# Identity matmuls in front of TensorE's waits in the first and the last image

**Profiler page.** One profiled execution on the slowest core, in us unless ns is written; L12 is line 12 of the kernel. 1 busy time (PEld: TensorE's weight loads), 2 busy tenths in 40 slices (PEclk: granted clock), 3 DMA queues, 4 the chain that ended last, 5 costly groups with the idle time before them and its releaser, 6 DMA issues.

```text
span 1012.5 us, 17127 instructions
## 1 busy us (share of the span) xinstructions
PE 956.6 (94%) x5472; PEld 646.0 (64%) x5472; DVE 765.2 (76%) x2457; ACT 598.8 (59%) x1366; POOL 327.4 (32%) x472
## 2 busy tenths in 40 slices
PE   4699999999999999999999999999999999999976
PEld 3445566777667676676667676676667666565555
DVE  4589668885898858986789858987788858877133
ACT  3045655566664776567655776557654776646734
POOL 5015323324242234324142244323242243313224
PEclk9999999999999999999999999999999999999989
DMA  2410022001220021101220021100320021200000
GB/s 63 135 49 20 2 68 75 2 2 38 56 62 2 2 76 39 41 1 25 68 63 2 2 75 28 52 3 14 79 62 2 1 61 31 58 2 2 11 1 21
DMA packets 32665, 35.28 MB, mean 35 GB/s; under 512 B 8769, under 2 KB 19009, under 8 KB 32449
## 3 DMA queue, kind: packets, MB, share of 16 engines
q1 hardware_dynamic: 32288, 33.68, 12.7%
q10 hardware_dynamic: 288, 0.52, 0.1%
HBM read 4.28 MB, written 4.19 MB: 8 GB/s over the span
## 4 chain that ended last, share of the span: by engine, by line
PE 83%; DVE 8%; ACT 4%; issue 2%; SPq 1%; DMA 1%; POOL 0%; ACTq 0%; POOLq 0%; DVEq 0%
PE bank_p L588 15%; PE bank_s L562 14%; PE bank_w L606 13%; PE bank_f L690 6%; PE bank_f L691 6%; PE bank_f L692 6%; PE bank_f L508 3%; PE bank_m L656 3%; PE bank_f L510 3%; PE bank_f L509 3%; ACT pt L1042 2%; DVE mx_far L778 2%; PE bank_m L526 2%; PE bank_m L621 2%; PE bank_m L641 1%
## 5 line engine op out<-in xcount | busy, mean ns | idle before, releaser
L1042 ACT ACTIVATE pt<-bank_p 128x512 f32<-128x512 f32 (+3 forms) x768 | 352.5, 491 | 252.9 <-PE bank_p L588 247.7
L562 PE MATMUL bank_s<-k_stack,q_stack 112*128 112x512 f32 (+3 forms) x768 | 271.5, 386 | 8.1 <-DVE mx L782 4.9
L782 DVE CUSTOM_DVE_ANT_0 bank_s<-bank_s,causal 128x384 f32<-128x384 f32 (+3 forms) x512 | 244.9, 506 | 40.7 <-PE bank_s L562 35.0
L588 PE MATMUL bank_p<-q_stack,k_stack 128*128 128x512 f32 (+3 forms) x768 | 257.3, 377 | 9.8 <-ACT pt L1042 8.9
L562 PEld LDWEIGHTS bank_s<-k_stack,q_stack 112*128 112x128 f32 x768 | 145.0, 195 | 99.3 <-DVE mx L782 44.4
L1193 POOL TENSOR_SCALAR_AFFINE_SELECT pt<-pt 128x512 f32<-128x512 f32 x128 | 81.7, 639 | 389.1 <-ACT pt L1042 389.1
L588 PEld LDWEIGHTS bank_p<-q_stack,k_stack 128*128 128x128 f32 x768 | 139.5, 190 | 97.2 <-ACT pt L1042 65.7
L778 DVE TENSOR_REDUCE mx_far<-bank_s 128x1 f32<-128x512 f32 x256 | 166.6, 682 | 19.5 <-PE bank_s L562 18.4
L606 PE MATMUL bank_w<-pt,v 128*32 128x512 f32 (+3 forms) x1536 | 161.8, 499 | 0.5 <-POOL pt L1193 0.3
L690 PE MATMUL bank_f<-wex_h,hid_h 128*128 128x512 f32 x256 | 103.5, 404 | 2.2 <-DVE sel L949 1.4
L691 PE MATMUL bank_f<-wex_l,hid_h 128*128 128x512 f32 x256 | 101.3, 396 | 0.0
(11 more groups left out here) (132 smaller groups left out, 1293.6 us busy)
## 6 DMA issues: line engine op xcount, KB each, us to landing
q_stack<-qk_h SPq DMA_DIRECT2D x128, 64.0 KB, 2.2
k_stack<-qk_h SPq DMA_DIRECT2D x128, 64.0 KB, 2.3
q_stack<-qk_l SPq DMA_DIRECT2D x64, 64.0 KB, 2.2
k_stack<-qk_l SPq DMA_DIRECT2D x64, 64.0 KB, 2.3
out<-h SPq DMA_DIRECT2D x16, 256.0 KB, 2.7
x_sb<-x_t SPq DMA_DIRECT2D x16, 64.0 KB, 2.2
hid<-w_expert SPq DMA_DIRECT2D x1, 1024.0 KB, 5.9
pos_sb<-pos ACTq DMA_DIRECT2D x2, 256.0 KB, 3.6
```

Source lines behind the costliest of these rows:

```text
L562: nc.tensor.matmul(s_bank[s % 2][:, 0:cols], q_stack[0:STACK, half, hd, t % HT * P:(t % HT + 1) * P], k_stack[0:STACK, hd // 2, key_place( ...
L588: nc.tensor.matmul(p_bank[p % 2][:, q0:HALF], k_stack[:, hd // 2, key_place(i, kt // HT), kt % HT * P:(kt % HT + 1) * P], q_stack[:, half, ...
L782: nc.vector.tensor_tensor_reduce(src, src, causal[:, HALF - cols:HALF], 1.0, -3.0e38, ALU.add, ALU.max, mx[:, u, col:col + 1]).then_inc(s_ ...
L1042: nc.scalar.activation(pt[:, k % PT_SLOTS, j, q0:HALF], p_bank[p % 2][:, q0:HALF], ACT.Exp, scale=0.25).then_inc(exp_done, 1)
```

**Timings so far.**

| what | value |
|---|---|
| time, median of 3 runs | 1012.73 us (1012.27 to 1013.23) |
| span of the profiled execution | 1012.5 us |
| TensorE matmuls (PE) busy | 956.6 us, 94% of the span |
| VectorE (DVE) busy | 765.2 us, 76% |
| ScalarE (ACT) busy | 598.8 us, 59% |
| PE's share of the chain that ended last | 83% |
| granted TensorE clock, mean of the span | 0.995 |
| granted clock, 970 to 980 us and 980 to 990 us | 0.97 and 0.69 |
| granted clock, 976 to 978, 978 to 980, 980 to 986, 986 to 988 us | 1.00, 0.84, 0.50, 0.95 |

**Task.**

```python
h = x.reshape(8, 1024, 29) @ W + position_table            # tokens, 128 channels
z = layernorm(h)
Q, K, V = heads(z @ Wq + bq), heads(z @ Wk + bk), heads(z @ Wv + bv)   # 8 heads of 16
attn = softmax((Q @ K.T + causal_mask) / 4) @ V
h = h + merge_heads(attn) @ Wo + bo
f = layernorm(h) * ln_scale + ln_bias
shared = swiglu(f @ shared_in.T) @ shared_out.T + shared_out_b
# gates choose one of 2 groups of 4 experts, and 2 of its 4 experts, for each token
he = swiglu(f @ expert_in.T)
routed = cnt @ expert_out_bias + sum(comb[:, e] * (he @ expert_out[e].T) for e in range(8))
return h + shared + routed
```

**Modification.** A helper, `fill`, issues matmuls of the identity with itself (128x128 float32) into a bank that nobody reads before it is written anew. In image 0 it runs in front of the waits of `emb`, `turn1`, `q`, `k` and `v` of each half, with the counts of `FRONT_FILL`: 68 matmuls in all, the first 7 of which wait for `ident` alone. One more stands in front of each of the 32 scores of image 0's first two units. In the last image 5 stand in front of the second expert step of tile 3, and 6 in front of the gates of half 1. A float32 matmul of this kind shows as two instructions in the profile. No other stage or wait is changed, and no order.

```diff
--- before.py
+++ after.py
@@ -235,6 +235,12 @@
     for n in range(0, B - 2):
         PROGRAM[engine] += woven(WEAVE[engine], n)
     PROGRAM[engine] += woven(LAST[engine], B - 2, B - 1)
+
+
+FRONT_FILL = {"emb": (7, 3), "turn1": (8, 14), "q": (8, 3), "k": (7, 6), "v": (7, 5)}
+
+
+LAST_FILL = {("expert", HT - 1, 1): 5, ("gates", 1): 6}
 
 
 MISC = ("emb", "turn1", "q", "k", "v", "to", "ant", "oproj", "z2t", "gates", "counts", "shared", "turn")
@@ -514,9 +520,18 @@
                 if before(i, *st):
                     pe.wait_ge(m_taken, before(i, *st))
 
+            def fill(bank, many):
+
+                for _ in range(many):
+                    nc.tensor.matmul(bank[:, 0:P], ident[:], ident[:], start=True, stop=True)
+
             def front(i, st):
                 kind, half = st
                 n = half_no(i, half)
+                if i == 0:
+                    if n == 0 and kind == "emb":
+                        pe.wait_ge(ident_made, 1)
+                    fill(f_bank[0], FRONT_FILL[kind][half])
                 if kind == "emb":
                     pe.wait_ge(x_in[half], (i + 1) * 16)
                     if i == 0:
@@ -552,6 +567,8 @@
                 u, t, j, diag = SCORES[s]
                 g, half = UNITS[u]
                 hd = g * G4 + j
+                if i == 0 and s < UNIT_S[1]:
+                    fill(f_bank[0], 1)
                 if s == UNIT_S0[u]:
                     pe.wait_ge(q_in[half][g], (i + 1) * 96)
                 if s == UNIT_S0[u] + half * ROWS:
@@ -695,6 +712,8 @@
 
             def stage(i, st):
 
+                if i == B - 1:
+                    fill(w_bank, LAST_FILL.get(st, 0))
                 if st[0] == "score":
                     score(i, st[1])
                 elif st[0] == "turn":
```

**Estimate beforehand.** The prediction took TensorE, with its in-order list, to bound the kernel. About 4.2 us from image 0's front and 2.0 us from the tail, less about 0.3 us, made 5.9 us, so 1006.8 us, range 1003.6 to 1010.2 us.

**Effect.** The edit hardly moved the run time (-0.16%).

| | median, us | executions |
|---|---|---|
| before | 1012.96 | 21 (1010.44 to 1014.09) |
| after | 1010.99 | 21 (1009.49 to 1013.0) |

The ratio is 0.9984, with a 95% interval of 0.9977 to 0.9991. The change saves about 2.0 us, or 0.16%. The forecast was 1006.8 us, 5.9 us less than the 1012.73 us measured before it. The kernel is faster, but by a third of that.

The account below looks back on a forecast made before the run.

Parts of the forecast that it names:

- the first term: Image 0's front up to the first stack DMAs: `emb`, `turn1` and `q` should win 1.3 us.
- the 4.2 us of the sum: Image 0's front to 63.6 us: all its estimated gains together, about 4.2 us.
- the terms behind: Image 0's front after the first stack DMAs: second `k` 0.65 us, scores to 50 us about 0.8, then 1.5.
- The reading that image 0 ran at 1.2 GHz: Image 0 until about 64 us: low clock despite the printed 1.00, as a 512-column pass takes 0.63 us.
- From about 8 to 10 us: Image 0's front: the fills, standing in TensorE's waits, should bring full clock from then on.
- That it then stays: Image 0 after about 8 to 10 us: full clock taken to last, with no later fall priced in the front.
- 0.65 us for the second `k`: Image 0's front, where the DMA queue sets the pace to 33 us: the second `k` wins 0.65 us.
- 0.8 us for the scores to 50 us: Image 0's scores to 50 us win about 0.8 us, as VectorE is busy 10.48 of 17.05 us.
- The last term: Image 0, 50 to 63.6 us: VectorE becomes the limit at full clock; at most 2.27 us won, 1.5 taken.
- 1.7 us (2.0 less 0.3 for fills that outlast their waits): Tail: clock should hold; gates win about 0.7 us, two steps 0.65 us each; outlasting fills cost about 0.3.

**Why the prediction was right in its direction and wrong in its size.**

**The main cause of the shortfall: the first fills stand on the path.** The prediction gave `emb`, `turn1` and `q` a gain of 1.3 us up to the first stack DMAs and put no cost on the 7 fills ahead of the first embedding, which were taken to wait for the identity alone (made at 1.66 us). But TensorE's list begins with a wait for the token weights, before any stage, and in the changed kernel the fills began only when these had landed, at 4.43 us. At the low clock they took 3.36 us, and the first embedding started at 7.58 us instead of 4.57 us. The faster projections had made this up by the first `v`, at 23 us (-0.07 us). But the first stack DMA had been issued 1.54 us late, at 20.38 us, and the first keys' 2.31 us late. The first score had to wait for them and started at 30.63 us instead of 28.67 us. In that wait the clock fell, the fills, scores and passes behind it ran at the low clock, and at 33.7 us the front was 2.75 us late. With the wait for the token weights moved behind those 7 fills the kernel took 1007.96 us, against 1011.14 us for the changed kernel on the same chip; with the 7 fills left out it took 1009.0 us on another chip. So their place cost 3.2 us by the medians and 2.6 us by the ratios to the kernel before, more than the change as a whole gains. Without that cost the kernel is 5.1 us below the kernel before by the medians (1007.96 against 1013.09 us), near the 5.9 us that were forecast. The step that failed is the first term, "up to the first stack DMAs a gain of 1.3 us": measured, a loss of 1.54 us.

**The 1.3 us would not have lasted either.** With the 7 fills ahead of that wait the first stack DMA was issued at 17.78 us, 1.06 us earlier than before. But the next two issues took 2.40 us instead of 1.23 us, the first keys went out 0.11 us later than before, and at 33.7 us the front was 0.55 us late. In the six traces whose front has fills these two issues took 1.92 to 2.46 us, and a 16 KB packet of the queue that loads instructions moved between 20 and 25 us; in the two traces without fills in the front they took 1.23 us, and there was no such packet. The pages count, over the whole execution, packets, MB and share of the engines:

```profile
q8 instruction: 44, 0.72, 0.3%
...
q8 instruction: 46, 0.75, 0.3%
```

The first line is the kernel before, the second the changed one. That the fills' own instructions bring the packet, and the packet the delay, fits this but was not tested. So it is partly luck that the front, with the 7 fills out of the way, gave 4.5 us on the trace of before, near the 4.2 us of the sum: up to 33.7 us it lost 0.55 us, and the terms behind gave 5.0 us instead of 2.95 us.

**The printed clock and the durations.** The reading that image 0 ran at 1.2 GHz although the profile prints a granted clock of 1.00 was right: a 512-column pass went from 0.63 us to 0.39 us in `q` of half 0. The Trainium skill, page "TensorE: Matmul & The Clock Gate", section "Part 1: The HAM clock gate", says that the throttled clock is the default and that activity releases it, and it warns that clock events in traces can't be fully trusted. The trace of before agrees with both: 1.00 is printed from 0 us on, passes take 0.63 us until about 63 us, and 0.39 us once TensorE has been busy almost without a break (7.15 of 7.30 us up to 63.6 us).

**When the clock rises.** "From about 8 to 10 us" was right, even with the late start. With no fill ahead of the first embedding, which started at 4.31 us, the clock rose between 9.2 and 11.5 us, the embeddings and the fills after them having kept TensorE busy from 4.31 us on.

**That it then stays.** This was assumed and wrong. It fell at about 29.5 us, in the 1.92 us in which the first score waited for its keys; only one fill stands ahead of that score. It was at 0.50 until about 36.3 us. With the first 7 fills ahead of the wait for the token weights, nine fills in front of that score held the clock at 1.00. That put the front 0.8 us further ahead in the trace, of which 0.3 us came from ahead of the nine fills, and changed nothing measurable in the median (1008.06 us against 1007.96 us, on two chips). The queue of stack DMAs takes most of it back: ScalarE's `qk_h` for the queries came 2.05 us earlier and for the keys 0.8 us.

**From 33 to 64 us.** The terms were 0.65 us for the second `k`, 0.8 us for the scores to 50 us and 1.5 us from there on. Measured in the traces, by how far the same VectorE instructions had moved: 0.68 us, 1.33 us (from 2.07 us late to 0.74 us late) and 3.0 us (to 2.29 us early at 75 us). The mechanism was right, as VectorE sets the pace at full clock: it was busy for 5.84 of 6.30 us and 6.84 of 7.30 us in the stretches from 50 and from 56.3 us. The last term was too small: 2.4 us were won by 63 us, and 0.9 us more at 65.6 us, where the low clock of before had left 1.22 us of idle time to VectorE; 0.3 us was given back.

**The tail.** The clock held there in both traces of the changed kernel: `gates` took 1.08 us instead of 1.69 us, and the tail gained 1.5 us on the trace of before, where the prediction had 1.7 us (2.0 less 0.3 for fills that outlast their waits). In the medians the tail's fills alone gave 1.4 us (1011.68 against 1013.09 us), but leaving them out of the changed kernel cost nothing (1011.05 against 1011.14 us). Without them the fall of the clock was shorter in that trace than before, and lost 0.7 us instead of 1.5 us. The five shortest executions of each show this 0.7 us (1010.80 to 1010.95 us without, 1009.99 to 1010.34 us with), the medians don't: the changed kernel's lies in a second group of its executions, at 1011.14 to 1011.54 us. What made these longer stays open.

**One trace was taken for the kernel before.** Where the clock rises and falls differs between executions, and the gain is smaller against the median than against that trace. With the front as before the clock was seen to rise near 58 us in one execution and near 64 us in another, which moved the front's end by about 1.5 us. The trace of before has the late rise and the longest fall in the tail; its span, 1012.5 us, is 1.1 us above the median span of 29 other executions. The same section of the Trainium skill says that the gate's time base runs freely, without a reset at the kernel's start, so that the transition moves from run to run. The two traces agree that it moves; they don't show why. So 3.7 us between two traces are 2.0 us between medians (against its median the execution traced before was some 1.2 us long, the one after 0.5 us short), and a range of 1003.6 to 1010.2 us around a sum from one trace was too narrow above.

**What to carry to other kernels.**

Work that is meant to keep TensorE's clock up is free only in idle time that it can reach: before such matmuls are put into an in-order list, look for the wait that stands ahead of them, and price them at the low clock (here 0.48 us each, against 0.24 us). Fill each wait of the stretch, the one for a DMA too, and look afterwards at what the freed microseconds run into; here it was a queue that issued one stack DMA per 0.6 us or more. And where the clock moves from run to run, take the cost of a fall from several traces, not from one.

**What the runs showed of the hardware.**

- The granted clock can be printed as 1.00 from the start of a program whose TensorE runs at 1.2 GHz: in the kernel before it read 1.00 for the first 63 us, while passes took 0.63 us. Durations of one shape tell the level: 0.63 and 0.39 us for a 512-column pass.
- The clock also fell in the midst of work, with TensorE busy for 1.7 of 2 us. With the first 7 fills ahead of the wait for the token weights it happened near 871 us in the profiled execution; this is the busy time by stretch of TensorE, TensorE's loads, VectorE, ScalarE and GpSimd, with the granted clock behind them:

```profile
868.00:870.00 2.00, 1.72 (x10) 1.14 (x9) 2.00 (x5) 1.45 (x5) 1.09 (x1) 1.00 0.27 70
870.00:872.00 2.00, 2.00 (x10) 1.81 (x10) 1.29 (x11) 0.91 (x2) 0.78 (x2) 0.60 0.00 0
872.00:874.00 2.00, 2.00 (x11) 0.64 (x10) 0.63 (x6) 0.65 (x2) 0.00 (x0) 0.54 0.03 8
```

  VectorE is busy without a break ahead of the fall and TensorE has gaps between its matmuls. The lead over the trace of before shrank from 4.47 to 2.93 us between 834 and 884 us, so this fall cost 1.5 us. That execution took 1009.77 us, while four of its kernel took 1007.31 to 1008.32 us. With the fills of the last image alone the profiled execution had such a fall near 875 us, and with the first 7 fills left out one near 58 us, so part of the spread of these kernels probably comes from such falls.
